# Q and K stacks with four heads in one 4 KB piece, stores by group, and two more blocks masked by GpSimd alone

**Trace summary.** One profiled execution on the slowest core, in us unless ns is written; L12 is line 12 of the kernel. 1 busy time (PEld: TensorE's weight loads), 2 busy tenths in 40 slices (PEclk: granted clock), 3 DMA queues, 4 the chain that ended last, 5 costly groups with the idle time before them and its releaser, 6 DMA issues.

```text
span 440.2 us, 9825 instructions
## 1 busy us (share of the span) xinstructions
PE 421.2 (96%) x3264; PEld 321.2 (73%) x3290; DVE 345.2 (78%) x956; ACT 350.9 (80%) x610; POOL 288.5 (66%) x183
## 2 busy tenths in 40 slices
PE   7797988999999999999999999999999999999997
PEld 5474666776677777777777777776777888888885
DVE  6888797788888988988897998889898583636252
ACT  3578997999987999988898998989998582727170
POOL 0298644999869999987999695699995702020000
PEclk9699999999999999999999999999999999999999
DMA  7979999979999897999969999999923001010101
GB/s 208 348 238 299 326 354 319 282 254 337 368 299 290 327 313 246 342 391 313 304 203 314 335 315 355 305 275 291 376 89 109 1 0 48 1 48 0 48 1 48
DMA packets 71478, 102.56 MB, mean 233 GB/s; under 512 B 4742, under 2 KB 38022, under 8 KB 71430
## 3 DMA queue, kind: packets, MB, share of 16 engines
q1 hardware_dynamic: 71426, 101.96, 73.8%
q10 hardware_dynamic: 4, 0.00, 0.0%
HBM read 87.26 MB, written 14.68 MB: 232 GB/s over the span
## 4 chain that ended last, share of the span: by engine, by line
PE 50%; DMA 14%; ACT 13%; DVE 8%; issue 7%; POOL 7%; SPq 0%; another core or an unknown queue 0%; DVEq 0%; ACTq 0%; POOLq 0%
PE bank_t L1041 10%; DMA ring<-in_fside_Bx16xSxS 9%; PE bank_t L1147 7%; ACT scores L808 7%; PE bank_c L1053 6%; POOL ring L565 5%; PE bank_s L1026 4%; PE bank_c L1163 4%; ACT probs L817 4%; DMA stack_k<-term_rows 4%; PE bank_m L1163 3%; PE bank_s L1147 2%; DVE scores L1377 2%; PE bank_m L1082 2%; PE bank_m L957 2%
## 5 line engine op out<-in xcount | busy, mean ns | idle before, releaser
L565 POOL TENSOR_TENSOR ring<-ring,mask_add 128x1024 f32<-128x1024 f32 x95 | 201.4, 2150 | 35.9 <-DMA ring<-in_fside_Bx16xSxS 35.9
L1377 DVE CUSTOM_DVE_ANT_0 scores<-bank_s,ring 128x512 f32<-128x512 f32 x256 | 170.5, 685 | 35.0 <-PE bank_s L1026 22.2
L808 ACT ACTIVATE scores<-scores,row_low 128x512 f32<-128x512 f32 x256 | 178.2, 725 | 11.1 <-DVE row_low L1377 10.7
L1041 PE MATMUL bank_t<-cst,scores 128*128 128x128 f32 x1024 | 153.9, 273 | 5.5 <-ACT probs L817 4.0
L1041 PEld LDWEIGHTS bank_t<-cst,scores 128*128 128x128 f32 x1024 | 126.5, 141 | 36.1 <-ACT scores L808 7.3
L1026 PE MATMUL bank_s<-stack_k,stack_q 96*128 96x512 bf16 x256 | 98.1, 383 | 3.7 <-DMA stack_k<-term_rows 2.1
L817 ACT ACTIVATE probs<-bank_t 128x512 f32<-128x512 f32 x160 | 94.9, 593 | 5.3 <-PE bank_t L1041 4.8
L1387 DVE COPY probs<-bank_t 128x512 f32<-128x512 f32 x96 | 65.9, 687 | 0.2 <-PE bank_t L1041 0.2
L1053 PE MATMUL bank_c<-probs,V 128*32 128x256 f32 x1024 | 61.9, 382 | 0.4 <-issue 0.4
L1053 PEld LDWEIGHTS bank_c<-probs,V 128*32 128x32 f32 x1024 | 30.2, 109 | 22.1 <-issue 5.6
L893 ACT ACTIVATE g_now<-bank_t,b_col 128x512 f32<-128x512 f32 x24 | 16.6, 690 | 35.5 <-PE bank_t L1147 33.6
(11 more groups left out here) (163 smaller groups left out, 566.3 us busy)
## 6 DMA issues: line engine op xcount, KB each, us to landing
ring<-in_fside_Bx16xSxS SPq DMA_DIRECT2D x128, 512.0 KB, 9.0
stack_q<-term_rows SPq DMA_DIRECT2D x15, 384.0 KB, 7.7
stack_k<-term_rows SPq DMA_DIRECT2D x15, 384.0 KB, 9.9
term_rows<-parts SPq DMA_DIRECT2D x14, 384.0 KB, 6.5
term_rows<-parts SPq DMA_DIRECT2D x14, 256.0 KB, 6.3
term_rows<-parts SPq DMA_DIRECT2D x18, 128.0 KB, 5.6
probs<-in_x SPq DMA_DIRECT2D x4, 512.0 KB, 7.9
w_raw<-in_L_cond_W SPq DMA_DIRECT2D x2, 1024.0 KB, 7.2
```

What stands on the lines that cost most here:

```text
L565: pool.tensor_tensor(src, src, mask_add[:, bass.ds(b * NT + q, 2), :], ALU.add).then_inc(masked, 1)
L808: act.activation(scores[:, u % NSC, :], scores[:, u % NSC, :], ACT.Exp, scale=-1.0, bias=row_low[:, u % NSC:u % NSC + 1]).then_inc(exped, 1)
L1041: mm = pe.transpose(t_bank(b, u)[:, P * k:P * k + P], scores[:, u % NSC, P * k:P * k + P], ident)
L1377: dve.tensor_tensor_reduce(out=scores[:, u % NSC, :], in0=s_bank(b, u)[:, :], in1=ring[:, slot_of(b, c), u % 4 // 2, u % 2, :], scale=-1.0 ...
```

**Old kernel.**

| what | before |
|---|---|
| median of 3 runs | 440.35 us |
| the profiled execution: its time, its span | 441.97 us, 440.2 us |
| TensorE busy | 421.2 us (96%) |
| VectorE, ScalarE, GpSimd busy | 345.2, 350.9, 288.5 us |
| score matmul, 96x512 bf16, x256 | 98.1 us busy, 383 ns each |
| mask matmul on TensorE, 128x512 bf16, x40 | 15.2 us busy, 380 ns each |
| feed-forward matmul, 128x512, x144 | 34.8 us busy, 393 ns each |
| mask add on GpSimd, 128x1024, x95 | 201.4 us busy, 2150 ns each, idle before 35.9 us, all for the ring's loads |
| stack reads, 384 KB each, x15 and x15 | 7.7 us (q) and 9.9 us (k) from issue to landing |
| stores to term_rows | 128 to 384 KB, 5.6 to 6.5 us from issue to landing |
| DMA | 102.56 MB, 71478 packets, mean 233 GB/s |

**Task.**

```python
q = (x @ Wq + bq).reshape(B, S, N_HEAD, HEAD_DIM).transpose(0, 2, 1, 3)
k = (x @ Wk + bk).reshape(B, S, N_HEAD, HEAD_DIM).transpose(0, 2, 1, 3)
v = (x @ Wv + bv).reshape(B, S, N_HEAD, HEAD_DIM).transpose(0, 2, 1, 3)
scores = jnp.einsum('bhqd,bhkd->bhqk', q / math.sqrt(HEAD_DIM), k)
scores = scores + attention_bias                   # 4 x 16 x 512 x 512 float32
scores = jnp.where(src_mask, -jnp.inf, scores)
probs = jax.nn.softmax(scores, axis=-1)
ctx = jnp.einsum('bhqk,bhkd->bhqd', probs, v)
x = x + (ctx @ Wo + bo)
h = _ln(x) * g2 + beta2
return x + (_gelu2(h @ W1 + b1) @ W2 + b2)
```

**Patch.**

- `term_rows` is laid out as (matrix, half, term, row, token). In a half's 64 rows, the four heads of one feature are neighbours, so that one row of a stack is one run of 4 KB in DRAM (before: four runs of 1 KB).
- So that the parts come out in that order of rows, the columns of Wq and Wk are permuted within each group as they are rounded (four ScalarE instructions after a scaling instead of two, four VectorE instructions instead of two). The biases bq and bk are permuted by a matmul with a permuted identity, which GpSimd writes at the start.
- Stores are made by half: twelve DMAs for a pair of matrices instead of six, each of 64 rows; each group has a semaphore, so that a stack waits for its own group alone.
- In batches 1, 2 and 3, GpSimd adds the mask in all units of blocks 1 and 2 as well.
- At the start, the first half of ring place 3 is loaded between the first stores and the first stack.

```diff
+GROUP = 4
+HALF_SIDE = GROUP * DH
-POOL_ALONE = [[], [3, 4, 5], [3, 4, 5], [3]]
+POOL_ALONE = [[], [1, 2, 3, 4, 5], [1, 2, 3, 4, 5], [1, 2, 3]]
-        term_rows = nc.dram_tensor("term_rows", (4, P, len(TERMS), S), BF16, kind="Internal").ap()
+        term_rows = nc.dram_tensor("term_rows", (4, 2, len(TERMS), HALF_SIDE, S), BF16, kind="Internal").ap()
...
-            in_dram = [(stored_first if first and g == 0 else stored[g // 2], stored_before(b + 1))]
+            in_dram = [(stored[g], stored_before(b + 1))]
...
             for dst, m in ((stack_q, g // 2), (stack_k, 2 + g // 2)):
-                eng.dma_start(dst[:, g % 2, :, :], term_rows[m, r:r + 64].rearrange("(h d) s n -> (d s) h n", h=4))\
+                eng.dma_start(dst[:, half, :, :].rearrange("p h n -> p (h n)"),
+                              term_rows[m, half].rearrange("s (d h) n -> (s d) (h n)", h=GROUP))\
                     .then_inc(stacked[g % 2], 16)
+        def w_read(w):
+            return w.rearrange("p (g h d) -> p g d h", h=GROUP, d=DH)
+        def w_rows(w):
+            return w.rearrange("p (g d h) -> p g d h", h=GROUP, d=DH)
...
+        def store_piece(eng, m, part, half, lo, hi, step):
+            r = HALF_SIDE * half
+            n = (hi - lo) // step + 1
+            return eng.dma_start(term_rows[m, half, lo:hi + 1:step, :, :].rearrange("s r n -> r s n"),
+                                 parts[r:r + HALF_SIDE, part, m:m + 1, :].broadcast_to([HALF_SIDE, n, S]))
...
-            for side, part, lo, hi, step in STORES:
-                m = 2 * side + i
-                n = (hi - lo) // step + 1
-                eng.dma_start(term_rows[m, :, lo:hi + 1:step, :],
-                              parts[:, part, m:m + 1, :].broadcast_to([P, n, S])).then_inc(stored[i], 16)
+            for half in range(2):
+                for side, part, lo, hi, step in STORES:
+                    store_piece(eng, 2 * side + i, part, half, lo, hi, step).then_inc(stored[2 * i + half], 16)
...
-            store_half(sp, 0, stored_first)
+            store_half(sp, 0)
+            load_bias(0, 3, first=True, halves=range(1))
             stack(sp, 0, 0, first=True)
-            load_bias(0, 3, first=True)
-            store_half(sp, 1, stored[0])
+            load_bias(0, 3, first=True, halves=range(1, 2))
+            store_half(sp, 1)
...
+            pool.tensor_copy(w_rows(b_order), w_read(ident)).then_inc(ordered, 1)
...
-            act.activation(w_qk_parts[:, 0, :, 0:D], w_qk[:, :, 0:D], ACT.Copy, scale=DH ** -0.5).then_inc(w_rounded, 1)
-            act.activation(w_qk_parts[:, 0, :, D:2 * D], w_qk[:, :, D:2 * D], ACT.Copy).then_inc(w_rounded, 1)
+            act.activation(w_qk[:, :, 0:D], w_qk[:, :, 0:D], ACT.Copy, scale=DH ** -0.5).then_inc(wscaled, 1)
+            act.wait_ge(wscaled, 1)
+            for i in range(2):
+                for c in range(NC):
+                    act.activation(w_rows(w_qk_parts[:, 0, c, D * i:D * i + D]), w_read(w_qk[:, c, D * i:D * i + D]), ACT.Copy)\
+                        .then_inc(w_rounded, 1)
...
+            pe.matmul(bank_s[1][:, 0:4], b_order, b_read[:, :], start=True, stop=True).then_inc(b_turned, 1)
...
-                dve.scalar_tensor_tensor(out=w_qk_parts[:, 1, :, D * i:D * i + D], in0=w_qk[:, :, D * i:D * i + D],
-                                         scalar=1.0 if i else DH ** -0.5, in1=w_qk_parts[:, 0, :, D * i:D * i + D],
-                                         op0=ALU.mult, op1=ALU.subtract).then_inc(w_split, 1)
+                for c in range(NC):
+                    dve.wait_ge(w_rounded, NC * i + c + 1)
+                    mm = dve.tensor_tensor(w_rows(w_qk_parts[:, 1, c, D * i:D * i + D]), w_read(w_qk[:, c, D * i:D * i + D]),
+                                           w_rows(w_qk_parts[:, 0, c, D * i:D * i + D]), ALU.subtract)
+                mm.then_inc(w_split, 1)
```

More of the change, by code:

```diff
@@ L155, in rotate_then_attend_then_feed_forward @@
         b_qk = sb("b_qk", [P, 4])
+        b_read = sb("b_read", [P, 4])
         bv_row = sb("bv_row", [P, D])
@@ L215, in rotate_then_attend_then_feed_forward @@
         ident = cst[:, C_ID:C_ID + P]
+        b_order = scores[:, 0, 0:P]
         h_now = V_next[:, :, :, :].rearrange("p t h w -> p t (h w)")
@@ L245, in rotate_then_attend_then_feed_forward @@
         bias_in = [[sem(f"bias_in{i}_{h}") for h in range(2)] for i in range(RING)]
-        stored = [sem(f"stored{i}") for i in range(2)]
+        stored = [sem(f"stored{i}") for i in range(4)]
         stacked_soon = sem("stacked_soon")
@@ L261, in rotate_then_attend_then_feed_forward @@
         sin_part = sem("sin_part")
-        stored_first = sem("stored_first")
+        b_turned = sem("b_turned")
+        ordered = sem("ordered")
         stat_done = sem("stat_done")
@@ L403, in stack, with store_half @@
             through = [] if first else [(qk_done, b * UNITS + 16 * (g - 1))]
-            in_dram = [(stored_first if first and g == 0 else stored[g // 2], stored_before(b + 1))]
+            in_dram = [(stored[g], stored_before(b + 1))]
             await_all(eng, *through, *in_dram)
-            r = 64 * (g % 2)
+            half = g % 2
             if first and g == 0:
                 for dst, m in ((stack_q, 0), (stack_k, 2)):
-                    eng.dma_start(dst[:, 0, 0:2, :], term_rows[m, 0:32].rearrange("(h d) s n -> (d s) h n", h=2)).then_inc(stacked_soon, 16)
+                    eng.dma_start(dst[:, 0, 0:2, :], term_rows[m, 0].rearrange("s (d h) n -> (s d) h n", h=GROUP)[:, 0:2, :]).then_inc(stacked_soon, 16)
                 for dst, m in ((stack_q, 0), (stack_k, 2)):
-                    eng.dma_start(dst[:, 0, 2:4, :], term_rows[m, 32:64].rearrange("(h d) s n -> (d s) h n", h=2)).then_inc(stacked[0], 16)
+                    eng.dma_start(dst[:, 0, 2:4, :], term_rows[m, 0].rearrange("s (d h) n -> (s d) h n", h=GROUP)[:, 2:4, :]).then_inc(stacked[0], 16)
                 return
             for dst, m in ((stack_q, g // 2), (stack_k, 2 + g // 2)):
-                eng.dma_start(dst[:, g % 2, :, :], term_rows[m, r:r + 64].rearrange("(h d) s n -> (d s) h n", h=4))\
+                eng.dma_start(dst[:, half, :, :].rearrange("p h n -> p (h n)"),
+                              term_rows[m, half].rearrange("s (d h) n -> (s d) (h n)", h=GROUP))\
                     .then_inc(stacked[g % 2], 16)
+        def w_read(w):
+            return w.rearrange("p (g h d) -> p g d h", h=GROUP, d=DH)
+        def w_rows(w):
+            return w.rearrange("p (g d h) -> p g d h", h=GROUP, d=DH)
         def stored_before(b):
             return b * (16 * len(STORES))
-        def store_half(eng, half, done):
-            r = 64 * half
+        def store_half(eng, half):
             for stage, made in enumerate((cast1, cast2, rest2)):
@@ L427, in store_half @@
                         eng.wait_ge(made, of + 1)
-                        n = (hi - lo) // step + 1
-                        eng.dma_start(term_rows[2 * of, r:r + 64, lo:hi + 1:step, :],
-                                      parts[r:r + 64, part, 2 * of:2 * of + 1, :].broadcast_to([64, n, S])).then_inc(done, 16)
+                        store_piece(eng, 2 * of, part, half, lo, hi, step).then_inc(stored[half], 16)
+        def store_piece(eng, m, part, half, lo, hi, step):
[3 more added lines that the diff above has]
+                                 parts[r:r + HALF_SIDE, part, m:m + 1, :].broadcast_to([HALF_SIDE, n, S]))
         def store_parts(eng, b, i):
@@ L464, in _ @@
             for v, at in ((bq, 0), (bk, 2)):
-                sp.dma_start(b_qk[:, at:at + 2], v).then_inc(proj_in, 16)
+                sp.dma_start(b_read[:, at:at + 2], v).then_inc(proj_in, 16)
             sp.dma_start(w_v[:, :, :], wv.rearrange("(c p) n -> p c n", p=P)).then_inc(proj_in, 16)
@@ L471, in load_mask, with load_bias @@
                              mask[lo:hi].rearrange("b o (t p) k -> p (b o t) k", p=P)).then_inc(mask_in[i], 16)
-            def load_bias(b, c, first=False):
+            def load_bias(b, c, first=False, halves=range(2)):
                 slot = slot_of(b, c)
@@ L479, in load_bias @@
                 src = bias[b]
-                for i in range(2):
+                for i in halves:
                     if not first:
@@ L531, in _ @@
                 batch(b, b == B - 1)
-            for i in range(2):
+            for i in range(4):
                 sp.wait_ge(stored[i], stored_before(B))
@@ L757, in _ @@
             act.wait_ge(proj_in, 16 * 6)
-            act.activation(w_qk_parts[:, 0, :, 0:D], w_qk[:, :, 0:D], ACT.Copy, scale=DH ** -0.5).then_inc(w_rounded, 1)
-            act.activation(w_qk_parts[:, 0, :, D:2 * D], w_qk[:, :, D:2 * D], ACT.Copy).then_inc(w_rounded, 1)
+            act.activation(w_qk[:, :, 0:D], w_qk[:, :, 0:D], ACT.Copy, scale=DH ** -0.5).then_inc(wscaled, 1)
[4 more added lines that the diff above has]
+                        .then_inc(w_rounded, 1)
```

(22 more changed lines are left out.)

**Estimate beforehand.** It took no engine alone to set the pace: TensorE nearly full, with the path running through a transfer about once a batch. 440.35 - 1.8 - 2.0 - 0.4 + 0.6 + 0.5 + 0.2 = 437.5 us, range 433.0 to 442.0.

**Outcome.** New time over old: 1.0219, so slower.

The kernel after the change takes 450.51 us (median of 4 runs, 447.90 to 452.87) against 440.49 us for the kernel before on the same chip (4 runs, 440.15 to 441.19). The ratio is 1.0219, with a 95% interval of 1.0164 to 1.0273: it is slower, by 10 us, and its runs spread more. The profiled execution after took 449.47 us, its span is 447.7 us (before: 440.2 us).

The account below looks back on a forecast made before the run.

Parts of the forecast that it names:

- the term for the store issues: SyncE's queue: 84 issues instead of 42, 3.8 us more ahead of ring loads at seven places, mostly hidden: 0.5 us lost.
- Masks moved to GpSimd: Twelve mask matmuls leave TensorE, 1.8 us gained; six mask adds of 2.15 us join GpSimd, 0.6 us lost.
- The prediction's way to a slower kernel: GpSimd and ring loads: late adds plus longer issues cost about 1 us a batch, giving 443 us; slower had chance 0.20.
- A GpSimd that never makes up the adds: GpSimd, full in the next stretch, never makes up two more adds a batch, so its parts and masks come later.
- The longer issues ahead of the loads: SyncE's queue: with GpSimd's late adds, longer issues ahead of ring loads make each batch grow by about 1 us.
- 4 KB runs: Stack reads: a quarter of the packets, 0.5 us less DMA per pair, about 0.5 us a batch on the path: 2 us.
- The start and the early half place: Start: ScalarE 1.7 us longer, mostly covered by TensorE's filler, 0.2 us lost; early half place fills a queue gap, 0.4 gained.

**Why the prediction was wrong.**

It said 437.5 us, in a range of 433.0 to 442.0, and faster; measured were 450.5 us against 440.5, so slower. The step that failed is the term for the store issues. The main cause of the slowdown is that each store of 128 rows was made as two of 64 rows.

- **Store issues: "mostly hidden by the ring's depth: 0.5 us". This is the failed step, and the main cause.** The count was seen rightly: 84 issues instead of 42 in the batches, 3.8 us more of queue time at each place. But the price was 13 us when this alone was done to the kernel before (454.65 us against 441.39), and 10.7 us came back when it alone was undone in the kernel after (439.83 us against 450.51). What was missed first is what stands behind the stores on the queue. It is not only the loads of the ring, the five places through which the bias comes, but also the stack read, which brings the parts of q and k for the next batch's scores and had landed only just in time. At the start of batch 1 it was issued 3.8 us later, and TensorE waited 3.53 us for it where it had waited 0.47 us; with six stores put back the wait was 0.17 us. Secondly, the second row of twelve issues cost not 3.8 us more but 6.4 (11.42 against 5.01 us), as its last four took 1.3 to 1.8 us each. Thirdly, the ring is not slack: GpSimd, which adds the mask to the bias in it, stood waiting for its loads 35.9 us even before, and 52.1 us when the stores alone were split. In the kernel after it stood 31.0 us, against 18.4 us with the six stores put back. What this third part costs on the path is not shown: TensorE got no later while GpSimd worked off the late loads of batch 1.
- **The clock, not in the prediction.** After the wait of 3.53 us the granted clock was 0.60 in the mean for 4.3 us, and three units took 1.7 us longer than at the full clock. The wait and the clock together make 4.7 of the 7.3 us by which the feed-forward began late in the profiled execution.
- **Masks moved to GpSimd: 1.8 us gained, 0.6 us lost.** The direction was right. The kernel before with this part alone gained 3.0 us (438.42 us) where a net 1.2 us was forecast, but part of that lead stood already before the changed blocks, so that no term can be called mis-sized. The prediction's way to a slower kernel had two halves. A GpSimd that never makes up the adds did not happen: it was full for 60 us of batch 1 with this part alone, and TensorE was still busy 19.7 of 20 us. With this part undone in the kernel after, the time stayed at 451.52 us. The longer issues ahead of the loads did happen, and cost far more than the 1 us a batch set down there.
- **4 KB runs: 2 us.** No row stood behind the 0.5 us of DMA time for a pair of reads, nor behind the part that reaches the path. With six stores and either run length the kernel took 439.83 us (4 KB) and 440.32 us (1 KB), with intervals that overlap: no gain is shown, though one of 2 us is not excluded either. The DMA time was 323.0 us with 4 KB and 328.7 us with 1 KB, 0.38 us for each pair of reads, but two other kernels with runs of 1 KB had 324.9 and 323.2 us. The Trainium skill, in Perfetto Trace Analysis, "DMA Optimizations", says that batching small transfers, 2 KB to 4 or 8 KB for example, can dramatically improve throughput. The runs here show no such gain from 1 KB to 4 KB.
- **The start and the early half place: 0.2 us lost, 0.4 us gained.** ScalarE's rounding of the weights for q and k took 0.63 us of scaling and then 2.25 us in four instructions, where it had taken two of 0.6 us; that is the 1.7 us longer that was forecast. TensorE's first projection began at 20.00 us, where it had been 20.70, in the profiled executions, so that no loss is seen there. All parts but the doubled stores together took 439.83 us, and the masks alone 438.42: these parts and the 4 KB runs gave nothing that could be measured with six stores, if not a loss of about 1 us.

What stays open: how the loss divides between queue time and the smaller transfers themselves. With the twelve stores dealt out so that loads of one ring place stand between two sixes, the kernel took 446.99 us, still 5.4 us more than the kernel before: the length of the row explains at most a part of the loss. Stores of 128 rows in twelve issues, which would tell the number of issues from their size, were not tried. Why the last issues of the second row take two to three times as long is not shown either; in the kernel before, two stack reads issued in the same stretch took 1.35 and 1.82 us as well. Nor is it shown why splitting the stores in the kernel before cost 3 us more (454.65 us) than the kernel after took with the masks undone (451.52 us), which differs by the 4 KB runs, the waits by group and the start. The Trainium skill, in Perfetto Trace Analysis, "DMA Instruction — HWDGE (DVE, Sync)", says that the profiled duration of such an issue runs from the wait for the descriptor generator to the end of the issue after the descriptors are generated, and holds none of the movement of data. The trace agrees in that a store whose issue took 0.6 us landed only 3.5 to 4.8 us after it began.

**What to carry to other kernels.**

Count issues on a queue as work of their own: here a store of half the bytes took the same 0.61 us of SyncE's queue, so a layout that needs its stores cut in two costs at least 3.7 us for each row of six, and what stands behind them in program order goes out later. Here that cost 10 to 13 us in all. Ask first which transfer behind the stores is issued latest against its use (here the stack read, for which TensorE waited 3.53 us instead of 0.47); the depth of a ring protects only the ring. Do not count on a gain from fewer packets for the same bytes until a run shows it: here 8640 fewer brought none that could be measured.

**What the runs showed of the hardware.**

- The issue of a store on SyncE's queue had a median of 0.612 us with 64 rows and 0.630 us with 128 rows; it didn't fall with the bytes. In the second row of twelve at the start of batch 1 the first eight took 0.59 to 0.74 us and the last four 1.32 to 1.82 us. Stack reads on the same queue took 0.33 us to 1.82 us in the kernel before.
- The same 101.96 MB took 75.0% of the 16 engines' span in 71042 packets and 73.7% in 62402 packets (packets of 4 KB instead of four of 1 KB). Two other kernels with 71426 packets had 73.8% of 440.2 us and 74.1% of 436.2 us, so the effect of the packets' length does not stand out from the differences between profiles.
- After 3.53 us in which TensorE waited, its granted clock fell, to a mean of 0.60 over the next 4.3 us, though it worked again: a wait was paid for one and a half times. In two more kernels with twelve stores in a row it waited 4.63 and 4.77 us at the same place, and the granted clock was 0.60 and 0.63 in the 4.2 to 4.3 us from there. With the stores spread it waited 2.37 us there, and the granted clock stayed at 1.00.
